# Expert tiles of 128 rows in place of pairs of 256 in a graph attention and expert kernel

## The chip, the cores and the metric

The kernel runs on one core of a Trainium2 chip. The metric is the device time of one execution in microseconds (us); the time before is the median of three runs. A profile is one further execution, recorded by the hardware profiler.

## The reference, cut to what matters

A graph attention layer over 6,250 nodes and 200,000 edges is followed by a feed-forward layer with 8 experts, of which every node uses 2. The change is in the second layer only:

```python
mu = jnp.mean(x, axis=-1, keepdims=True)
var = jnp.mean(jnp.square(x - mu), axis=-1, keepdims=True)
xn = (x - mu) * jax.lax.rsqrt(var + EPS) * gamma + beta
logits = jnp.einsum('bsd,de->bse', xn, Wr) + br
top_vals, top_idx = jax.lax.top_k(logits, K)          # K = 2 of E = 8
w = jax.nn.softmax(top_vals, axis=-1)
...
for e in range(E):
    h = jax.nn.gelu(jnp.einsum('bsd,dh->bsh', xn, W1[e]) + b1[e], approximate=False)   # 256 -> 512
    y_e = jnp.einsum('bsh,hd->bsd', h, W2[e]) + b2[e]                                  # 512 -> 256
    y = y + y_e * w_full[..., e, None]
```

The output is the layer's input plus `y`, for every node, in float32.

## The kernel before

Four phases run one after the other: `phase_prepare` (projections), `phase_attention` (the edges, most of the time), `phase_node` (output projection, normalised rows into `z_table`, `out` written with the layer's input, choice of experts) and `phase_experts`.

`phase_node` gives each of the 2 x 6,272 (row, expert) choices a place in `place_table`, one region of columns per expert. `map_places` (L1388) counts, from the totals, how many pairs of 128-row columns each expert fills (a pair is `PAIR` = 256 places) and writes `pair_bounds`, the first pair of each expert, and `expert_of`. The table is then read back into `core.places`: for each place the row's number and its weight. Places that hold nothing carry a row number out of bounds, which the indirect DMAs skip. There are `PAIRS` = 56 pairs, the most that can be needed; the last expert's loop runs over those left over.

`phase_experts` (L1537) then handles one pair `T` per turn, on four engines that meet at semaphores only:

- POOL (GpSimd) issues, in program order, `gather(T)` and `add(T - 3)`. `gather` (L1573) reads 2 x 128 rows of `z_table` by indirect DMA into the one buffer `rows`; it waits until the gathers before have landed (`rows_in`) and until TensorE has turned the pair before (`tp_done`). `add` (L1583) adds 2 x 128 rows of `y` into `out` by indirect DMA with accumulation; it waits until all earlier adds have landed (`added`), because two adds may hold the same row, and for each half until DVE has written it (`y_done`).
- TensorE (PE) turns the next pair (L1636, four transposes into `tp`), then multiplies with `w1` into four banks `hp` (L1651, 256 columns each; float32 is recorded as two passes per product) and with `w2` into one bank `yp` per half (L1659). Its loop is a hardware loop per expert, from `pair_bounds`; ahead of an expert it waits for that expert's weights.
- ACT applies gelu from `hp` to `hT` (L1674), four a pair, in the same loops; ahead of the first it waits for `yp_done`, since `hT` has one slot.
- DVE scales and shifts the turned rows into `xnT` (L1606, after the `hp` products of the pair before have read it), then for each half adds the bias from `yp` into `y` (L1620) and scales it by the row's weight (L1623). `y` has two slots of a pair; DVE waits for the add of two pairs before.
- SP loads the weights of experts 2 to 7, one after the other (`load_expert`).

Of the kernel before, what the change touches and what calls it, by code (L numbers as in the profile page):

```python
# [23 lines left out]
ALU = mybir.AluOpType  # L24
ACT = mybir.ActivationFunctionType
F32 = mybir.dt.float32
# [4 lines left out]
P = 128  # L31
# [33 lines left out]
PAIR = 2 * P  # L65

PAIRS = -(-(ROWS * TOP + EXPERTS * (PAIR - 1)) // PAIR)
PAIRS = PAIRS - 1 if ROWS * TOP + EXPERTS * (PAIR - 1) < PAIRS * PAIR else PAIRS
PLACES = 2 * PAIRS
# [7 lines left out]
REGION = 2 * -(-ROWS // PAIR)  # L77
COLUMNS = (EXPERTS - 1) * REGION + 2 * (PAIRS - EXPERTS + 1)
# [1052 lines left out]
def phase_node(nc, core, d):  # L1131
# [3 lines left out]
    with ExitStack() as st:  # L1135
# [17 lines left out]
        pair_i = sb("g_pair_i", [1, PAIRS], I32)  # L1153
# [4 lines left out]
        own_pair = sb("g_own_pair", [1, PAIRS], F32)  # L1158
# [21 lines left out]
        later = sb("g_later", [1, PAIRS, EXPERTS], F32)  # L1180
        expert = sb("g_expert", [1, PAIRS], F32)
        taken = sb("g_taken", [PLACES, P, 2], I32)
        ids = sb("g_ids", [PLACES, P], F32)
        gaps = sb("g_gaps", [PLACES, P], F32)
        lead = sb("g_lead", [P, 5, PLACES], F32)
# [35 lines left out]
        with nc.Block() as block:  # L1221
# [33 lines left out]
            def _(pool):  # L1255
# [5 lines left out]
                pool.iota(pair_i[:, :], pattern=[[1, PAIRS]], base=0, channel_multiplier=0).then_inc(iotas, 1)  # L1261

                for t in range(GROUPS_OF):
                    pool.wait_ge(placed, t + 1)
                    for n in range(FIRST_OF[t], LAST_OF[t] + 1):
                        for r in range(TOP):
# [7 lines left out]
                                        bass.IndirectOffsetOnAxis(ap=source_i[0:PLACES, 0:1], axis=0)  # L1274
# [3 lines left out]
            def _(dve):  # L1278
# [109 lines left out]
                def map_places():  # L1388
                    dve.wait_ge(count_done, 1)
                    then(dve.tensor_scalar(count_i[:, 0, :], pos_ps[0][:, 128:128 + EXPERTS], float(PAIR - 1), None, ALU.add))  # L1390
                    then(dve.tensor_scalar(count_i[:, 1, :], count_i[:, 0, :], PAIR.bit_length() - 1, None,
                                           ALU.arith_shift_right))
                    then(dve.tensor_scalar(pairs[:, 0, :], count_i[:, 1, :], 1.0, None, ALU.max))
                    dve.tensor_scalar(jump[:, 0, :], pairs[:, 0, :], -2.0, float(REGION), ALU.mult, ALU.add)
                    then(dve.tensor_tensor_scan(pairs[:, 1, :], core.ones[:, 0:EXPERTS], pairs[:, 0, :], 0.0, ALU.mult, ALU.add))
                    then(dve.tensor_scalar(jump[:, 1, :], pairs[:, 1, :], 2.0, own_column[:, 0:1], ALU.mult, ALU.is_le))
# [5 lines left out]
                    dve.memset(core.pair_bounds[:, EXPERTS:], PAIRS)  # L1402
                    dve.tensor_copy(core.pair_bounds[:, 1:EXPERTS], pairs[:, 1, 0:EXPERTS - 1])
                    then(dve.tensor_tensor(later[:, :, :],
                                           own_pair[:, :].unsqueeze(2).to_broadcast([1, PAIRS, EXPERTS]),
                                           pairs[0:1, 1, :].unsqueeze(1).to_broadcast([1, PAIRS, EXPERTS]), ALU.is_ge))
# [3 lines left out]
                def fill_places():  # L1410
# [3 lines left out]
                    then(dve.tensor_copy(lead[:, 0, :], o_tp[0][:, 0:PLACES]))  # L1414
# [3 lines left out]
                    dve.tensor_copy(core.places[:, :, 0], id_ps[:, 0:PLACES])  # L1418
# [74 lines left out]
            def _(pe):  # L1493
# [38 lines left out]
                pe.transpose(o_tp[0][:, 0:PLACES], gaps[:, :], core.ident[0:PLACES, 0:PLACES]).then_inc(gaps_tp, 1)  # L1532
                pe.wait_ge(ids_done, 1)
                pe.transpose(id_ps[:, 0:PLACES], ids[:, :], core.ident[0:PLACES, 0:PLACES]).then_inc(ids_tp, 1)


def phase_experts(nc, core, d):  # L1537

    with ExitStack() as st:
# [3 lines left out]
        xnT = sb("e_xnT", [P, KC, PAIR], F32)  # L1543
        hT = sb("e_hT", [P, HC, PAIR], F32)
        y = sb("e_y", [P, 2, 2, D], F32)
        tp = ps("e_tp", [P, KC, PAIR], F32)
        hp = [ps(f"e_hp{i}", [P, 512], F32) for i in range(HC)]
        yp = [ps(f"e_yp{i}", [P, 512], F32) for i in range(2)]
        zeroed, tp_done, xnT_done, hp_done, gelu_done, yp_done, y_done, added = (
            core.sem("e_" + n) for n in ("zeroed", "tp", "xnT", "hp", "gelu", "yp", "y", "added"))  # L1550
        yp_used = core.sem("e_yp_used")
        rows_in = core.sem("e_rows_in")

        with nc.Block() as block:
# [6 lines left out]
            def _(pool):  # L1561
# [190 lines left out]
```

## Time and profile before

| | us |
|---|---|
| median of three runs | 2944.03 (2941.22 to 2950.26) |
| the profiled execution | 2950.24 |
| its span, first to last instruction | 2948.4 |
| start of the expert phase (first gather issued) | 2514.9 |
| first and last add issued | 2540.1 and 2942.1 |

Times inside the profile count from the span's start. The span is 2948.4 us of the 2950.24. Engine names in the rows: PE is TensorE's matmul stream and PEld its weight loads, DVE is VectorE, ACT ScalarE, POOL GpSimd, SP SyncE. "Busy" leaves out waits, branches and the issuing of DMAs by SP; on POOL the issue of an indirect DMA is work of the engine and counts. "L1583" is a line of the kernel before. "To landing" runs from the start of the issuing instruction to the last of the semaphore's increments. "<-" names what ended a wait.

### The profile page before, as it was taken

The numbers are of one execution on the slowest core, as the hardware profiler recorded it, in microseconds if no ns is written. First come the engines' busy times: TensorE is split into PE (matmuls) and PEld (weight loads), VectorE is DVE, ScalarE is ACT, GpSimd is POOL, SyncE is SP. The second block draws the span as 40 slices with busy tenths as digits, with TensorE's granted clock in tenths as the row PEclk, the third lists the DMA queues.
The fourth block names the chain that finished last, engine by engine and source line by source line (L and its number), as shares of the span: only waits on it lengthen the run. The fifth ranks groups of instructions, "written<-read, shape, count | busy, mean of one in ns | idle before, by whom it ended". The sixth has DMA issues, their size and how long they took to land. (4 is left out here: it accounts for less than half of the span.)

```text
span 2948.4 us, 52790 instructions
## 1 busy us (share of the span) xinstructions
PE 2586.4 (88%) x12050; PEld 1989.5 (67%) x12050; DVE 2325.6 (79%) x5314; ACT 1946.7 (66%) x5970; POOL 2015.8 (68%) x2023
## 2 busy tenths in 40 slices
PE   8978999998999988989899889989898762799998
PEld 5546667766666766766667667767676441688887
DVE  7858999999999999999999999999997874233333
ACT  1148888888888888888888888888887332322222
POOL 2047777777777777777777777777777156577776
PEclk9989999999999999999999999999999976899999
DMA  5567777777777777777777777777778474544342
GB/s 176 104 203 211 213 212 212 214 211 213 213 211 213 212 213 212 211 213 212 212 213 213 211 214 212 212 213 213 212 213 183 92 156 91 136 68 68 65 66 38
DMA packets 241331, 529.27 MB, mean 180 GB/s; under 512 B 63826, under 2 KB 122052, under 8 KB 240805
## 3 DMA queue, kind: packets, MB, share of 16 engines
q0 software_dynamic: 158576, 464.36, 57.2%
q1 hardware_dynamic: 75813, 54.89, 7.7%
q10 hardware_dynamic: 6672, 6.95, 0.8%
q8 instruction: 105, 1.72, 0.2%
q14 instruction: 165, 1.35, 0.2%
HBM read 485.79 MB, written 43.90 MB: 180 GB/s over the span
## 5 line engine op out<-in xcount | busy, mean ns | idle before, releaser
L795 POOL DMA_INDIRECT a_kv_ring<-kv_table,a_meta x1664 | 1600.9, 962 | 624.9 <-issue 453.6
L977 PE MATMUL a_total<-a_kv_ring,a_onehot 128*128 128x264 f32 x3264 | 912.5, 402 | 143.2 <-DVE a_total L889 141.6
L951 PE MATMUL a_q_edge<-acc,a_onehotT 128*128 x3328 | 897.5, 393 | 35.7 <-DVE a_prod L811 19.5
L951 PEld LDWEIGHTS a_q_edge<-acc,a_onehotT 128*128 128x128 f32 x3328 | 589.0, 192 | 236.5 <-issue 172.6
L977 PEld LDWEIGHTS a_total<-a_kv_ring,a_onehot 128*128 128x128 f32 x3264 | 558.8, 191 | 254.9 <-DVE a_kv_ring L877 165.1
L811 DVE TENSOR_TENSOR a_prod<-a_q_edge,a_kv_ring 128x512 f32<-128x512 f32 x832 | 568.1, 683 | 185.6 <-DVE a_att L820 105.6
L1048 ACT ACTIVATE a_onehot<-iota_bf,a_meta 128x128 f32<-128x128 bf16 x1664 | 576.1, 402 | 10.7 <-DMA a_meta<-meta_table 10.7
L877 DVE TENSOR_TENSOR a_kv_ring<-a_p,a_kv_ring 128x512 f32<-128x512 f32 x832 | 564.1, 678 | 6.2 <-ACT a_p L1096 6.2
L820 DVE TENSOR_REDUCE a_att<-a_prod 128x16 f32<-128x512 f32 x832 | 558.1, 671 | 0.4
L1074 ACT COPY acc<-a_total 128x264 f32 x815 | 309.1, 379 | 348.1 <-PE a_total L977 311.5
L1058 ACT ACTIVATE a_onehot<-a_onehot,ones 128x256 f32<-128x256 f32 x832 | 434.4, 522 | 0.1
L1076 ACT ACTIVATE a_total<-a_total,keep 128x264 f32<-128x264 f32 x815 | 377.5, 463 | 0.0
L1032 ACT COPY a_onehotT<-a_tp 128x256 f32<-128x256 f32 x832 | 309.2, 372 | 37.1 <-PE a_tp L938 33.8
L938 PE MATMUL a_tp<-ident,a_onehot 128*128 128x128 f32 x1664 | 320.8, 275 | 2.6 <-ACT a_onehot L1058 2.6
L938 PEld LDWEIGHTS a_tp<-ident,a_onehot 128*128 128x128 f32 x1664 | 236.5, 142 | 89.6 <-ACT a_onehot L1058 3.7
L1674 ACT ACTIVATE e_hT<-e_hp,b 128x256 f32<-128x256 f32 x224 | 104.8, 474 | 268.4 <-PE e_hp L1651 268.2
L1606 DVE TENSOR_SCALAR e_xnT<-e_tp,gamma,beta 128x256 f32<-128x256 f32 x112 | 55.8, 540 | 190.6 <-PE e_hp L1651 181.3
L1583 POOL DMA_INDIRECT out<-e_y,places x112 | 180.1, 1608 | 37.3 <-issue 33.2
L1651 PE MATMUL e_hp<-e_xnT,w 128*128 128x256 f32 x896 | 204.9, 382 | 0.0
L1659 PE MATMUL e_yp<-w,e_hT 128*128 128x256 f32 x896 | 202.5, 379 | 0.0
L1659 PEld LDWEIGHTS e_yp<-w,e_hT 128*128 128x128 f32 x896 | 170.2, 190 | 23.1
L1573 POOL DMA_INDIRECT e_rows<-z_table,places x114 | 120.3, 1056 | 91.3 <-PE e_tp L1636 72.2
(285 smaller groups left out, 2194.4 us busy)
## 6 DMA issues: line engine op xcount, KB each, us to landing
a_kv_ring<-kv_table,a_meta POOLq DMA_INDIRECT x1664, 3.7
kv_table<-p_kv SPq DMA_DIRECT2D x49, 256.0 KB, 2.0
w<-in_W SPq DMA_DIRECT2D x16, 512.0 KB, 4.8
a_begins<-begins_table SPq DMA_DIRECT2D x104, 64.5 KB
n_x<-in_x SPq DMA_DIRECT2D x49, 128.0 KB, 4.8
out<-acc SPq DMA_DIRECT2D x49, 128.0 KB
z_table<-n_z SPq DMA_DIRECT2D x49, 128.0 KB, 4.8
p_x_t<-in_x ACTq DMA_DIRECT2D x6, 896.0 KB, 6.7
```

The costliest lines, as they stand in the source:

```text
L795: pool.indirect_dma_start(kv_ring[:, 2 * slot + u, :], None, d["kv_table"], bass.IndirectOffsetOnAxis(ap=meta[:, c, 2 * n + u:2 * n + u + ...
L811: dve.tensor_tensor(prod[:, n % 2, :].rearrange("p (u k) -> p u k", u=2), q_edge[slot % 3][:, :].rearrange("p (u k) -> p u k", u=2), kv_ri ...
L820: dve.tensor_reduce(att[:, c, n * 2 * HEADS:(n + 1) * 2 * HEADS], prod[:, n % 2, :].rearrange("p (g k) -> p g k", k=DH), X, ALU.add).then_ ...
L877: dve.tensor_tensor(v, p.unsqueeze(3).to_broadcast([P, 2, HEADS, DH]), v, ALU.mult).then_inc(pv_done, 1)
L938: mm = pe.transpose(tp[s % 2][:, u * P:(u + 1) * P], onehot[:, (c * STEPS + s) % RING_STEPS, u, :], core.ident[:, :])
L951: mm = pe.matmul(q_edge[(c * STEPS + s) % 3][:, u * D:(u + 1) * D], onehotT[:, s % 2, u, :], core.acc[:, bass.ds(blk * W + (W + HEADS), D) ...
L977: mm = pe.matmul(total[:, 0:W], onehot[:, slot, u, :], kv_ring[:, 2 * slot + u, D - HEADS:2 * D], start=False, stop=True, skip_group_check ...
L1032: act.copy(onehotT[:, s % 2, :, :], tp[s % 2][:, 0:2 * P].rearrange("p (u e) -> p u e", u=2)).then_inc(onehotT_done, 1)
L1048: ins = act.activation(onehot[:, slot, u, :], core.iota_bf[:, :], ACT.Abs, scale=-1.0, bias=receiver[:, u:u + 1])
L1058: act.activation(onehot[:, slot, :, :], onehot[:, slot, :, :], ACT.Relu, scale=-1.0, bias=core.ones[:, 0:1]).then_inc(onehot_done, 1)
L1076: act.activation(total[:, 0:W], total[:, 0:W], ACT.Copy, scale=core.keep[:, bass.ds(at(STEPS, n - LAG), 1)]).then_inc(kept, 1)
L1659: mm = pe.matmul(yp[half][:, 0:D], hT[:, c, half * P:(half + 1) * P], core.w2[:, e, c, :], start=(c == 0), stop=(c == HC - 1))
```

## The change

A turn of the expert phase covers one tile of 128 places in place of a pair of 256. `TILES_E` = (12,544 + 8 x 127) // 128 = 105 tiles replace 56 pairs, and `map_places` counts in tiles. `gather` and `add` issue one indirect DMA each; the adds run 4 turns behind the gathers. `rows` holds two tiles; DVE copies a tile into a new buffer `now` (`keep_rows`), from which TensorE transposes, and a gather waits for that copy. `y` has three slots of a tile. `yp` is one bank in place of two. On ACT the wait for `yp_done` moves ahead of the loop over `c`; on TensorE the waits on gelu ahead of the first product go, and those ahead of the second are two in place of four. In `phase_node` only sizes change (105 columns in place of 112 in the tables). The core of the diff:

```diff
@@ constants
-PAIRS = -(-(ROWS * TOP + EXPERTS * (PAIR - 1)) // PAIR)
...
-PLACES = 2 * PAIRS
+
+TILES_E = (ROWS * TOP + EXPERTS * (P - 1)) // P
...
-REGION = 2 * -(-ROWS // PAIR)
...
+REGION = -(-ROWS // P)
...
@@ phase_experts
 def phase_experts(nc, core, d):
+    AHEAD = 4
         rows = sb("e_rows", [P, 2, D], F32)
-        xnT = sb("e_xnT", [P, KC, PAIR], F32)
-        hT = sb("e_hT", [P, HC, PAIR], F32)
-        y = sb("e_y", [P, 2, 2, D], F32)
-        tp = ps("e_tp", [P, KC, PAIR], F32)
+        now = sb("e_now", [P, D], F32)
+        xnT = sb("e_xnT", [P, KC, P], F32)
+        hT = sb("e_hT", [P, HC, P], F32)
+        y = sb("e_y", [P, 3, D], F32)
+        tp = ps("e_tp", [P, 512], F32)
         hp = [ps(f"e_hp{i}", [P, 512], F32) for i in range(HC)]
-        yp = [ps(f"e_yp{i}", [P, 512], F32) for i in range(2)]
-        zeroed, tp_done, xnT_done, hp_done, gelu_done, yp_done, y_done, added = (
-            core.sem("e_" + n) for n in ("zeroed", "tp", "xnT", "hp", "gelu", "yp", "y", "added"))
-        yp_used = core.sem("e_yp_used")
+        yp = ps("e_yp", [P, 512], F32)
+        tp_done, xnT_done, hp_done, gelu_done, yp_done, y_done, added, yp_used, copied, zeroed = (
+            core.sem("e_" + n) for n in ("tp", "xnT", "hp", "gelu", "yp", "y", "added", "yp_used", "copied", "zeroed"))
                 def gather(T):
                     if T >= 1:
-                        pool.wait_ge(rows_in, 32 * T)
-                        pool.wait_ge(tp_done, T)
-                    at = 2 * T if T < PAIRS else 0
-                    for half in range(2):
-                        pool.indirect_dma_start(rows[:, half, :], None, d["z_table"],
-                                                bass.IndirectOffsetOnAxis(ap=places[:, at + half, 0:1], axis=0),
-                                                bounds_check=last_node, oob_is_err=False).then_inc(rows_in, 16)
+                        pool.wait_ge(rows_in, 16 * T)
+                    if T >= 2:
+                        pool.wait_ge(copied, T - 1)
+                    pool.indirect_dma_start(rows[:, T % 2, :], None, d["z_table"],
+                                            bass.IndirectOffsetOnAxis(ap=places[:, T, 0:1], axis=0),
+                                            bounds_check=last_node, oob_is_err=False).then_inc(rows_in, 16)
                 def add(T):
                     if T >= 1:
-                        pool.wait_ge(added, 32 * T)
-                    for half in range(2):
-                        pool.wait_ge(y_done, 2 * T + half + 1)
-                        pool.indirect_dma_start(d["out"],
-                                                bass.IndirectOffsetOnAxis(ap=places[:, 2 * T + half, 0:1], axis=0),
-                                                y[:, T % 2, half, :], None, bounds_check=last_node,
-                                                oob_is_err=False, compute_op=ALU.add).then_inc(added, 16)
-                for T in range(PAIRS + 3):
-                    if T <= PAIRS:
+                        pool.wait_ge(added, 16 * T)
+                    pool.wait_ge(y_done, T + 1)
+                    pool.indirect_dma_start(d["out"], bass.IndirectOffsetOnAxis(ap=places[:, T, 0:1], axis=0),
+                                            y[:, T % 3, :], None, bounds_check=last_node,
+                                            oob_is_err=False, compute_op=ALU.add).then_inc(added, 16)
+                for T in range(0, TILES_E + AHEAD):
+                    if T < TILES_E:
                         gather(T)
-                    if T >= 3:
-                        add(T - 3)
-                pool.wait_ge(added, 32 * PAIRS)
+                    if T >= AHEAD:
+                        add(T - AHEAD)
+                pool.wait_ge(added, 16 * TILES_E)
             def _(dve):
-                dve.sem_inc(yp_used, 2)
+                dve.sem_inc(yp_used, 1)
                 dve.wait_ge(core.b2_in, 16)
                 def turn(T):
                     if T >= 1:
                         dve.wait_ge(hp_done, HC * T)
                     for k in range(KC):
-                        ins = dve.tensor_scalar(xnT[:, k, :], tp[:, k, :], core.gamma[:, k:k + 1],
+                        ins = dve.tensor_scalar(xnT[:, k, :], tp[:, k * P:(k + 1) * P], core.gamma[:, k:k + 1],
                                                 core.beta[:, k:k + 1], ALU.mult, ALU.add)
                     ins.then_inc(xnT_done, 1)
+                def keep_rows(T):
+                    if T >= 1:
+                        dve.wait_ge(tp_done, T)
+                    dve.wait_ge(rows_in, 16 * (T + 1))
+                    dve.tensor_copy(now[:, :], rows[:, T % 2, :]).then_inc(copied, 1)
+                keep_rows(0)
                 turn(0)
-                for T in range(PAIRS):
-                    if T + 1 < PAIRS:
+                keep_rows(1)
+                keep_rows(2)
+                for T in range(TILES_E):
+                    if T + 1 < TILES_E:
                         turn(T + 1)
                     e = dve.value_load(core.expert_of[0:1, T:T + 1], min_val=0, max_val=EXPERTS - 1)
-                    for half in range(2):
-                        dve.wait_ge(yp_done, 2 * T + half + 2)
-                        if T >= 2:
-                            dve.wait_ge(added, 32 * (T - 1))
-                        row = y[:, T % 2, half, :]
-                        dve.tensor_tensor(row.unsqueeze(1), yp[half][:, 0:D].unsqueeze(1),
-                                          core.b2[:, bass.ds(e, 1), :], ALU.add).then_inc(yp_used, 1)
-                        dve.wait_ge(yp_used, 2 * T + half + 3)
-                        dve.tensor_scalar(row, row, places[:, 2 * T + half, 1:2].bitcast(F32), None, ALU.mult
-                                          ).then_inc(y_done, 1)
+                    dve.wait_ge(yp_done, T + 2)
+                    if T >= 3:
+                        dve.wait_ge(added, 16 * (T - 2))
+                    row = y[:, T % 3, :]
+                    dve.tensor_tensor(row.unsqueeze(1), yp[:, 0:D].unsqueeze(1),
+                                      core.b2[:, bass.ds(e, 1), :], ALU.add).then_inc(yp_used, 1)
+                    dve.wait_ge(yp_used, T + 2)
+                    dve.tensor_scalar(row, row, places[:, T, 1:2].bitcast(F32), None, ALU.mult).then_inc(y_done, 1)
+                    if T + 3 < TILES_E:
+                        keep_rows(T + 3)
+                    elif T + 3 == TILES_E:
+                        dve.sem_inc(copied, 1)
                 def turn(T):
-                    need(pe, rows_in, (T + 1) * 32)
+                    need(pe, copied, T + 1)
                     need(pe, xnT_done, T)
-                    for half in range(2):
-                        for k in range(KC):
-                            mm = pe.transpose(tp[:, k, half * P:(half + 1) * P], rows[:, half, k * P:(k + 1) * P],
-                                              core.ident[:, :])
+                    for k in range(KC):
+                        mm = pe.transpose(tp[:, k * P:(k + 1) * P], now[:, k * P:(k + 1) * P], core.ident[:, :])
                     mm.then_inc(tp_done, 1)
                 turn(0)
                 for e in range(EXPERTS):
                     pe.wait_ge(core.w_in, 32 * (e + 1))
                     with pe.Fori(lo, hi) as T:
                         turn(T + 1)
-                        pe.wait_ge(xnT_done, T + 1)
                         for c in range(HC):
-                            pe.wait_ge(gelu_done, T * HC + c + 1)
                             for k in range(KC):
-                                mm = pe.matmul(hp[c][:, 0:PAIR], core.w1[:, e, k, c * P:(c + 1) * P], xnT[:, k, :],
+                                mm = pe.matmul(hp[c][:, 0:P], core.w1[:, e, k, c * P:(c + 1) * P], xnT[:, k, :],
                                                start=(k == 0), stop=(k == KC - 1))
                             mm.then_inc(hp_done, 1)
-                        for half in range(2):
-                            pe.wait_ge(yp_used, T * 2 + half + 1)
-                            for c in range(HC):
-                                if half == 0:
-                                    pe.wait_ge(gelu_done, T * HC + c + 1 + HC)
-                                mm = pe.matmul(yp[half][:, 0:D], hT[:, c, half * P:(half + 1) * P],
-                                               core.w2[:, e, c, :], start=(c == 0), stop=(c == HC - 1))
-                            mm.then_inc(yp_done, 1)
+                        pe.wait_ge(yp_used, T + 1)
+                        for c in range(HC):
+                            if c % 2 == 0:
+                                pe.wait_ge(gelu_done, T * HC + c + 2)
+                            mm = pe.matmul(yp[:, 0:D], hT[:, c, :], core.w2[:, e, c, :], start=(c == 0),
+                                           stop=(c == HC - 1))
+                        mm.then_inc(yp_done, 1)
-                act.sem_inc(gelu_done, HC)
                 for e in range(EXPERTS):
                     with act.Fori(lo, hi) as T:
+                        act.wait_ge(yp_done, T + 1)
                         for c in range(HC):
                             act.wait_ge(hp_done, T * HC + c + 1)
-                            if c == 0:
-                                act.wait_ge(yp_done, T * 2 + 1)
-                            act.activation(hT[:, c, :], hp[c][:, 0:PAIR], ACT.Gelu,
+                            act.activation(hT[:, c, :], hp[c][:, 0:P], ACT.Gelu,
                                            bias=core.b1[:, e * HC + c:e * HC + c + 1]).then_inc(gelu_done, 1)
```

## Rows read from the trace of the kernel before

**Rows 1.** Windows: us, busy (count) of PE, PEld, DVE, ACT, POOL; clock; DMA
```profile
2514.00:2531.00 17.00, 6.02 (x18) 4.82 (x19) 0.99 (x2) 1.97 (x3) 6.62 (x7) 0.50 0.68 226
2546.00:2920.00 374.00, 374.00 (x1834) 329.44 (x1834) 130.15 (x306) 101.42 (x210) 271.65 (x204) 1.00 0.41 66
```

**Rows 2.** Chain that ended last, from 2480 us: shares of that window
```profile
by line: PE e_hp L1651 41.8%; PE e_yp L1659 40.9%; PE e_tp L1636 5.6%; DMA e_rows<-z_table,places 1.4%; issue 0.7%; POOL out L1583 0.7%; POOL e_rows L1573 0.4%; POOL e_rows L1563 0.1%; DVE e_y L1620 0.1%; DVE e_y L1623 0.1%; DVEq L1620 0.0%
```

**Rows 3.** Chain that ended last, one pair: start us, us, what
```profile
2926.03 3.46 PE e_hp L1651 x16
2929.48 3.45 PE e_yp L1659 x16
2932.94 0.44 PE e_tp L1636 x4
2933.37 3.46 PE e_hp L1651 x16
```

**Rows 4.** Costliest groups, 2546 to 2920: count, busy us, mean ns, idle before
```profile
L1651 PEld LDWEIGHTS e_hp<-e_xnT,w 128*128 128x128 f32 x814 | 150.7, 190 | 18.4
L1674 ACT ACTIVATE e_hT<-e_hp,b 128x256 f32<-128x256 f32 x205 | 96.1, 474 | 255.2 <-PE e_hp L1651 255.0
L1606 DVE TENSOR_SCALAR e_xnT<-e_tp,gamma,beta 128x256 f32<-128x256 f32 x102 | 50.8, 540 | 161.1 <-PE e_hp L1651 161.1
L1620 DVE TENSOR_TENSOR e_y<-e_yp,b 128x256 f32<-128x256 f32 x102 | 43.3, 425 | 79.8 <-PE e_yp L1659 57.2 <-DMA out<-e_y,places 22.6
```

**Rows 5.** Order of time, 2646 to 2662: start us, us, what [idle before]
```profile
2647.69 1.07 POOL L1573 DMA_INDIRECT e_rows<-z_table,places  x1 [1.09 <-PE e_tp L1636]
2649.07 1.04 POOL L1573 DMA_INDIRECT e_rows<-z_table,places  x1 [0.31 <-issue]
2650.42 1.63 POOL L1583 DMA_INDIRECT out<-e_y,places  x1 [0.30 <-issue]
2652.36 1.59 POOL L1583 DMA_INDIRECT out<-e_y,places  x1 [0.30 <-issue]
```

**Rows 6.** Line 1583, to landing: all 112; at 2650.42, 2931.50, 2942.14
```profile
DMA to landing us min/median/max: 2.7/3.8/6.5
DMA to landing us min/median/max: 3.8/3.8/3.8
DMA to landing us min/median/max: 3.1/3.1/3.1
DMA to landing us min/median/max: 2.7/2.7/2.7
```

**Rows 7.** Order of time, end of the program
```profile
2931.50 1.59 POOL L1583 DMA_INDIRECT out<-e_y,places  x1 [0.30 <-issue]
2934.84 1.57 POOL L1583 DMA_INDIRECT out<-e_y,places  x1 [1.75 <-DMA out<-e_y,places]
2942.14 1.55 POOL L1583 DMA_INDIRECT out<-e_y,places  x1 [0.30 <-issue]
```

**Rows 8.** Order of time, start of the expert phase
```profile
2514.93 1.05 POOL L1573 DMA_INDIRECT e_rows<-z_table,places  x1 [0.27 <-POOL e_rows L1563]
2516.28 1.02 POOL L1573 DMA_INDIRECT e_rows<-z_table,places  x1 [0.31 <-issue]
2519.92 1.12 PE L1636 MATMUL e_tp<-ident,e_rows 128*128 128x128 f32 x4 [11.52 <-DMA e_rows<-z_table,places]
2526.99 5.81 PE L1651 MATMUL e_hp<-e_xnT,w 128*128 128x256 f32 x16
2540.08 1.63 POOL L1583 DMA_INDIRECT out<-e_y,places  x1 [0.30 <-issue]
```

**Rows 9.** DMA issues, 2520 to 2940: count, KB each, us to landing
```profile
w<-in_W SPq DMA_DIRECT2D x9, 512.0 KB, 4.6
```

**Rows 10.** Costliest groups from 2480 us on: the table loads
```profile
L1674 ACT ACT_TABLE_LOAD x7 | 9.0, 1283 | 45.7 <-PE e_hp L1651 45.7
```

**Rows 11.** Tile e_y from 2520: count, ns min/median/max, first and last start
```profile
L1623 DVE TENSOR_SCALAR e_y<-e_y,places x112: 352/353/656, 2535.1 to 2940.8; 128x256 f32<-128x256 f32 x112
```

More of the change, by code:

```diff
@@ L1179, in phase_node @@
         source_i = sb("g_source_i", [P, 1], I32)
[L1180 to L1185, printed above, removed]
+        later = sb("g_later", [1, TILES_E, EXPERTS], F32)
+        expert = sb("g_expert", [1, TILES_E], F32)
+        taken = sb("g_taken", [TILES_E, P, 2], I32)
+        ids = sb("g_ids", [TILES_E, P], F32)
+        gaps = sb("g_gaps", [TILES_E, P], F32)
+        lead = sb("g_lead", [P, 5, TILES_E], F32)
         inv_bank = ps("n_inv_l", [P, 512], F32)
@@ L1389, in map_places @@
                     dve.wait_ge(count_done, 1)
-                    then(dve.tensor_scalar(count_i[:, 0, :], pos_ps[0][:, 128:128 + EXPERTS], float(PAIR - 1), None, ALU.add))
-                    then(dve.tensor_scalar(count_i[:, 1, :], count_i[:, 0, :], PAIR.bit_length() - 1, None,
+                    then(dve.tensor_scalar(count_i[:, 0, :], pos_ps[0][:, 128:128 + EXPERTS], float(P - 1), None, ALU.add))
+                    then(dve.tensor_scalar(count_i[:, 1, :], count_i[:, 0, :], P.bit_length() - 1, None,
                                            ALU.arith_shift_right))
                     then(dve.tensor_scalar(pairs[:, 0, :], count_i[:, 1, :], 1.0, None, ALU.max))
-                    dve.tensor_scalar(jump[:, 0, :], pairs[:, 0, :], -2.0, float(REGION), ALU.mult, ALU.add)
+                    dve.tensor_scalar(jump[:, 0, :], pairs[:, 0, :], -1.0, float(REGION), ALU.mult, ALU.add)
                     then(dve.tensor_tensor_scan(pairs[:, 1, :], core.ones[:, 0:EXPERTS], pairs[:, 0, :], 0.0, ALU.mult, ALU.add))
-                    then(dve.tensor_scalar(jump[:, 1, :], pairs[:, 1, :], 2.0, own_column[:, 0:1], ALU.mult, ALU.is_le))
+                    then(dve.tensor_scalar(jump[:, 1, :], pairs[:, 1, :], 1.0, own_column[:, 0:1], ALU.mult, ALU.is_le))
                     then(dve.tensor_tensor(jump[:, 2, :], jump[:, 0, :], jump[:, 1, :], ALU.mult))
@@ L1401, in map_places @@
                     dve.memset(core.pair_bounds[:, 0:1], 0)
[L1402 removed]
+                    dve.memset(core.pair_bounds[:, EXPERTS:], TILES_E)
                     dve.tensor_copy(core.pair_bounds[:, 1:EXPERTS], pairs[:, 1, 0:EXPERTS - 1])
                     then(dve.tensor_tensor(later[:, :, :],
[L1405 to L1406 removed]
+                                           own_pair[:, :].unsqueeze(2).to_broadcast([1, TILES_E, EXPERTS]),
+                                           pairs[0:1, 1, :].unsqueeze(1).to_broadcast([1, TILES_E, EXPERTS]), ALU.is_ge))
                     then(dve.tensor_reduce(expert[:, :], later[:, :, 0:EXPERTS - 1], X, ALU.add))
@@ L1413, in fill_places @@
                     dve.wait_ge(gaps_tp, 1)
-                    then(dve.tensor_copy(lead[:, 0, :], o_tp[0][:, 0:PLACES]))
+                    then(dve.tensor_copy(lead[:, 0, :], o_tp[0][:, 0:TILES_E]))
                     then(dve.tensor_scalar(lead[:, 1, :], lead[:, 0, :], -1.0, None, ALU.mult))
@@ L1417, in fill_places @@
                     dve.wait_ge(ids_tp, 1)
-                    dve.tensor_copy(core.places[:, :, 0], id_ps[:, 0:PLACES])
+                    dve.tensor_copy(core.places[:, :, 0], id_ps[:, 0:TILES_E])
                     then(dve.tensor_scalar(lead[:, 4, :], lead[:, 0, :], 0.0, None, ALU.is_le))
@@ L1531, in _ @@
                 pe.wait_ge(gaps_done, 1)
-                pe.transpose(o_tp[0][:, 0:PLACES], gaps[:, :], core.ident[0:PLACES, 0:PLACES]).then_inc(gaps_tp, 1)
+                pe.transpose(o_tp[0][:, 0:TILES_E], gaps[:, :], core.ident[0:TILES_E, 0:TILES_E]).then_inc(gaps_tp, 1)
                 pe.wait_ge(ids_done, 1)
-                pe.transpose(id_ps[:, 0:PLACES], ids[:, :], core.ident[0:PLACES, 0:PLACES]).then_inc(ids_tp, 1)
+                pe.transpose(id_ps[:, 0:TILES_E], ids[:, :], core.ident[0:TILES_E, 0:TILES_E]).then_inc(ids_tp, 1)
 def phase_experts(nc, core, d):
+    AHEAD = 4
     with ExitStack() as st:
@@ L1706, in build @@
         core.pair_bounds = sb("pair_bounds", [P, EXPERTS + 1], I32)
-        core.expert_of = sb("expert_of", [1, PAIRS], I32)
-        core.places = sb("places", [P, PLACES, 2], I32)
+        core.expert_of = sb("expert_of", [1, TILES_E], I32)
+        core.places = sb("places", [P, TILES_E, 2], I32)
         phase_node(nc, core, d)
```

20 lines of the change are left out of this document (9 added, 11 removed).

## Prediction

> **What bounds the kernel now.** I read the expert phase alone, since nothing before it is made shorter by the diff. The windows come first: from 2546 to 2920 us TensorE is busy for all of its 374 us, at the full clock, while POOL is busy for 272 us and DVE for 130 [rows 1]. The chain of waits agrees: from 2480 us on it is 41.8% first product, 40.9% second product and 5.6% transposes, and nearly nothing of DMA or POOL [rows 2]. One pair in that chain is 3.46 (hp) + 3.45 (yp) + 0.44 (four transposes), so the next pair starts 7.34 us later [rows 3]; 56 such pairs are 411 us. The reader should see there that TensorE sets the pace, and then look for what is hidden behind it, because the change makes every turn half as long and only some of the hidden things become half as long too.
>
> The hidden thing that matters is the add into `out`. POOL issues one in 1.63 us [rows 5], and it has landed 3.8 us after that issue began: that is the median of all 112 and the value of the one at 2650.42 [rows 6]. `add(T)` waits until everything added before has landed. In a pair, two adds go out 1.94 us apart (2650.42 and 2652.36) and POOL then waits once: 1.94 + 3.8 = 5.7 us in a turn of 7.34. The round trip is covered, with 1.6 us to spare.
>
> **The change, part by part.** *Fewer places to compute.* 112 half pairs become 105 tiles. The rows to be served stay 12,544 (49 blocks of 128, two experts each), which is 98 full tiles' worth; 7 of the 105 are emptiness.
>
> *TensorE's turn.* A tile has 2 transposes, 16 first-product passes over 128 columns in place of 256, and 8 second-product passes over 256. The transposes are passes of 128 columns with a weight load each: 0.44 / 4 = 0.11 us [rows 3]. Priced like them the turn is 0.22 + 16 x 0.11 + 3.45 / 2 = 3.7 us. The other bound is that a weight load of 190 ns [rows 4] no longer hides: 0.22 + 16 x 0.19 + 1.73 = 5.0 us. I take 3.7, because the nearest row, also 128 columns with a load each, shows 0.11.
>
> *ACT and DVE.* Four gelus cost at most 4 x 0.474 = 1.9 us a tile even if 128 columns were no cheaper than 256 [rows 4]. DVE has at most 2 x 0.54 + 0.43 [rows 4] + 0.35 [rows 11] and the new copy. The copy of 128x256 from SBUF to SBUF isn't in the trace; the scale on the same bytes takes 0.35 [rows 11], and half of that is the least I would believe. So DVE has 2.0 to 2.2 us a tile. Both fit under 3.7. The first expert's loop loads the gelu table in every turn: 7 loads of 1.28 us [rows 10] become about 14. Here ACT waits for `yp_done` ahead of the loop, so the load should run while TensorE is on hp: until 1.5 us, then four gelus of about 0.4, with the second product held until the second of them; TensorE's turn is then about 4.1 us in these 14. If the load still follows the hp wait it is about 4.8 us, 5 us more in all.
>
> *The adds, now one round trip per tile.* `add(T)` waits for `added >= 16*T`, so no two adds are ever in flight. A turn of this chain is the landing plus the time until POOL starts again. The landing is 3.8 for a full tile and 2.7 for an empty one [rows 6]. For the restart there is one bare case: the add at 2931.50 landed 3.1 us later, at 2934.60 [rows 6], and the next began at 2934.84 [rows 7]: 0.24; back-to-back issues cost 0.30 [rows 5]. I take 0.27. So a turn is 3.8 + 0.27 = 4.07 us, which is above TensorE's 3.7. Two tiles cost 8.1 us where a pair cost 7.34. That is the step on which the forecast rests: the wait that had been covered once per pair stands uncovered on every tile.
>
> Queued behind that waiting add on POOL is `gather(T+5)`. The gather in front of it costs 1.05 us of issue and fits in the add's flight: 1.6 + 0.3 + 1.05 + 0.3 = 3.25 us after the add began. So the gather doesn't lengthen the turn. But gathers now come at 4.07 us each, `keep_rows` on DVE waits for them with TensorE's next `xnT` queued behind it, and TensorE will idle some 0.4 us a tile. Three y slots put DVE's wait for `added` three turns back, so that isn't the late one.
>
> *The two ends.* Today the first add starts at 2540.08 [rows 8]. After the change five gathers stand ahead of it, each waiting for the one before. A gather took up to 3.6 us (2516.28 to the transposes at 2519.92 [rows 8]): 2514.9 + 4 x 3.6 + 1.05 + 0.3 = 2530.7. By TensorE's side: second gather in at 2522.1, hp in half of 5.8 us at the low clock that this stretch still has [rows 1, 8], yp in twice 1.73, 0.8 for DVE: 2529.3 and POOL's restart. So the gathers are the later, and the chain starts 9 us earlier, at 2531. Weight loads run until 2545: nine of them land 4.6 us after issue [rows 9], and the slowest add of today, among these, took 6.5 [rows 6]. I add 1.6 us to each of three adds, 5 us, bounds 0 and 8.
>
> **The sum.** 98 x 3.8 + 7 x 2.7 + 104 x 0.27 = 372.4 + 18.9 + 28.1 = 419.4 us, and 5 of contention. The last landing is at 2531 + 424.4 = 2955.4, against 2942.14 + 2.7 = 2944.8 today [rows 6, 7]. What follows it stays. The profiled execution took 2950.24 us (span 2948.4), so it would take 2960.8; the median of the three runs, 2944.0, lies 6 us lower, and with the same shift of 10.6 it becomes 2954.6. I say 2955.
>
> The term decides finely: 0.1 us of landing or restart is 10 us. A landing of 3.7 with a restart of 0.24 and no contention gives 2937; 3.9 with 0.30 gives 2968.
>
> **Rivals.** *TensorE stays the bound, faster.* If a lone add lands and restarts within 3.7 us, the turn is TensorE's: 105 x 3.7 = 388.5 against 411, an end 22 us earlier with table loads (+6) and the earlier start (-4) nearly cancelling: 2922 us. Landings of 2.7 exist, but for empty adds. Against it stands the add at 2650.42, which had no other add in flight when issued and still took 3.8.
> The Trainium skill, DMA: Bandwidth & Descriptors (Anatomy of one DMA, the GpSimd path), fits a DMA issued from GpSimd as 2.0 us plus bytes over 436 GB/s, an estimate of 2.3 us for the 128 KB here. Taken as the whole round trip that would make this rival win; taken from the end of the issue it gives 3.9. The trace, 3.8 of which 1.63 is issue, sides with the second reading.
>
> *The issue itself gets longer, slower still.* `keep_rows` falls, in the steady order, just behind a gather's landing, while POOL issues an add. One scale of 353 ns took 656 when it met an add's issue at the end [rows 11], so the two can hold each other up. If each copy costs POOL its 0.2 to 0.3 us, the turn is 4.3 and the time about 2980. Against it: adds issued beside DVE's other work take 1.63 and 1.59, with hardly a difference.
> The Trainium skill, SBUF — State Buffer (Who interferes with whom), says that a VectorE copy of fp32 within SBUF can lock GpSimd out of the port with which it writes descriptors. No row here holds such a copy beside an issue.
>
> *TensorE's first product doesn't halve.* At 5.0 us a tile, 105 x 5.0 = 525, and the time is about 3055. The transposes' 0.11 us speaks against it, and so does nothing else; it is the far tail. A fall of the clock from idle gaps of 0.4 us would look alike; the full clock holds at present with no gap at all [rows 1].
>
> **Chances.** The add chain at about 4.07: 0.74. TensorE's turn at 3.7: 0.12. Longer issue: 0.10. No halving, or low clock: 0.04. A measurement of this kernel can tell 0.3%, about 8.8 us, from no change. Of the likeliest case's spread, 2937 to 2968, some three tenths lies under 2952.9; so within 0.3%: 0.22; faster: 0.12; slower: 0.66. The range, 2938 to 2978, leaves out the faster rival and the far tail.
>
> **What would show it.** Right: adds on POOL about 4.07 us apart, their idle ended by the add's own landing, TensorE some 90% busy with gaps that end at `e_now`, first add near 2531. Wrong: adds 3.7 apart with POOL waiting for DVE's `e_y` (first rival); issues of 1.8 us or more (second); hp passes at 0.19 us (third). A landing of a lone add that differs from 3.8 by 0.1 moves the result by 10 us in its direction.

## The result and the profile after

The changed kernel takes 2966.94 us (median of five runs, 2963.44 to 2969.72). The kernel before, run beside it, takes 2947.36. The ratio is 1.0076, 95% interval 1.0065 to 1.0088: slower by 19.6 us. The forecast was 2955 with a range of 2938 to 2978, and slower the likeliest. The profiled execution took 2969.61 us, its span 2967.8, against 2950.24 and 2948.4 before; the +19.4 between those two executions is what the steps below account for.

The same views as before, of the changed kernel. The windows, 2550 to 2950 us (length, busy time and count of PE, PEld, DVE, ACT, POOL; granted clock; DMA share and GB/s), and the chain that ended last, from 2480 us on:

```profile
2550.00:2950.00 400.00, 384.34 (x2559) 336.66 (x2558) 185.97 (x490) 151.60 (x400) 257.03 (x195) 1.00 0.38 61
```

```profile
by line: issue 50.3%; POOL e_rows L1570 21.3%; POOL out L1579 15.6%; DMA e_rows<-z_table,places 3.9%; DMA out<-e_y,places 0.6%; POOLq L1569 0.3%; POOL e_rows L1561 0.1%; POOLq L1578 0.0%; POOLq L1560 0.0%; POOLq L1218 0.0%
```

TensorE, which had not a gap in [rows 1], now stands still for 15.7 of 400 us, at the same full clock. The chain has moved over entirely: hp, yp and the transposes, 88% of it in [rows 2], are gone from it, and it runs along POOL. Its large "issue" part is time for which this view names no releaser; the groups name it. Costliest groups of the same stretch (count, busy us, mean ns, idle before and what ended it):

```profile
L1579 POOL DMA_INDIRECT out<-e_y,places x98 | 156.0, 1592 | 113.4 <-DMA out<-e_y,places 113.4
L1570 POOL DMA_INDIRECT e_rows<-z_table,places x97 | 101.9, 1051 | 29.9 <-issue 29.4 <-DMA e_rows<-z_table,places 0.5
L1610 DVE COPY e_now<-e_rows 128x256 f32<-128x256 f32 x97 | 43.3, 447 | 172.4 <-DMA e_rows<-z_table,places 172.3
L1642 PEld LDWEIGHTS e_tp<-ident,e_now 128*128 128x128 f32 x198 | 21.9, 141 | 46.1 <-DVE e_xnT L1601 42.7 <-issue 0.8
```

All 98 adds wait for the landing of the add before, 1.16 us each on top of their 1.59 us of issue. Before, the same wait came to 2.1 us in the whole phase, twice (us, times; line 1583 of the kernel before):

```profile
  DMA out<-e_y,places: 2.1, 2
```

The rows of DVE's copy and of the transposes' weight loads are the queue behind it: DVE's copy waits for a gather that POOL could only issue after the add, and TensorE's transposes wait for `xnT`, which stands behind that copy on DVE. Two adds and what lies between them that matters here, in order of time (start us, us, what, idle before; rows of the same stretch are left out):

```profile
2702.09 1.59 POOL L1579 DMA_INDIRECT out<-e_y,places  x1 [1.04 <-DMA out<-e_y,places]
2703.98 1.05 POOL L1570 DMA_INDIRECT e_rows<-z_table,places  x1 [0.30 <-issue]
2704.24 1.95 PE L1654 MATMUL e_hp<-e_xnT,w 128*128 128x128 f32 x16
2706.02 1.89 PE L1661 MATMUL e_yp<-w,e_hT 128*128 128x256 f32 x8
2706.09 1.59 POOL L1579 DMA_INDIRECT out<-e_y,places  x1 [1.06 <-DMA out<-e_y,places]
2706.95 0.33 DVE L1610 COPY e_now<-e_rows 128x256 f32<-128x256 f32 x1 [1.82 <-DMA e_rows<-z_table,places]
2707.20 0.71 DVE L1601 TENSOR_SCALAR e_xnT<-e_tp,gamma,beta 128x128 f32<-128x128 f32 x2
2707.97 0.20 PEld L1642 LDWEIGHTS e_tp<-ident,e_now 128*128 128x128 f32 x2 [0.45 <-DVE e_xnT L1601]
```

Add to add is 4.00 us here. Within the add's flight POOL issues the gather (2703.98 to 2705.03), then waits 1.06 us. Compare [rows 5]: there a second add left 0.3 us after the first, with no wait for it.

The start of the phase, then the last adds, and the landing time over all 105:

```profile
2511.27 1.08 POOL L1570 DMA_INDIRECT e_rows<-z_table,places  x1 [0.28 <-POOL e_rows L1561]
2516.08 1.02 POOL L1570 DMA_INDIRECT e_rows<-z_table,places  x1 [3.74 <-DMA e_rows<-z_table,places]
...
2532.79 1.76 POOL L1579 DMA_INDIRECT out<-e_y,places  x1 [0.30 <-issue]
...
2538.05 1.67 POOL L1579 DMA_INDIRECT out<-e_y,places  x1 [0.30 <-issue]
```

```profile
2952.45 1.55 POOL L1579 DMA_INDIRECT out<-e_y,places  x1 [2.39 <-DMA out<-e_y,places]
2955.43 1.55 POOL L1579 DMA_INDIRECT out<-e_y,places  x1 [1.43 <-DMA out<-e_y,places]
2958.42 1.55 POOL L1579 DMA_INDIRECT out<-e_y,places  x1 [1.43 <-DMA out<-e_y,places]
```

```profile
DMA to landing us min/median/max: 2.7/3.8/4.4
```

From the first add to the last landing (2958.42 + 2.7 = 2961.1) is 428.3 us. The 104 turns in it take 2958.42 - 2532.79 = 425.6, so 4.09 us each. The last three adds, of empty tiles, follow each other in 2.98.

### The profile page after: what moved, and what is told of

Its sections match the earlier page's. It is cut to its first block and busy times, and to the rows that moved or that the text cites. A ratio compares the mean times of both kernels' runs of the same rounds, so it can differ in the third digit from the quotient of the medians.

```text
span 2967.8 us, 55218 instructions
## 1 busy us (share of the span) xinstructions
PE 2587.9 (87%) x12762; PEld 1988.9 (67%) x12762; DVE 2381.2 (80%) x5503; ACT 1999.2 (67%) x6173; POOL 1986.6 (67%) x2007
## 5 line engine op out<-in xcount | busy, mean ns | idle before, releaser
L1045 ACT ACTIVATE a_onehot<-iota_bf,a_meta 128x128 f32<-128x128 bf16 x1664 | 576.0, 402 | 10.6 <-DMA a_meta<-meta_table 10.6
L1674 ACT ACTIVATE e_hT<-e_hp,b 128x128 f32<-128x128 f32 x420 | 150.9, 367 | 250.3 <-PE e_hp L1654 227.8
L1579 POOL DMA_INDIRECT out<-e_y,places x105 | 167.4, 1594 | 120.6 <-DMA out<-e_y,places 119.7
L1654 PE MATMUL e_hp<-e_xnT,w 128*128 128x128 f32 x1680 | 206.4, 276 | 0.0
L1610 DVE COPY e_now<-e_rows 128x256 f32<-128x256 f32 x105 | 45.7, 436 | 199.6 <-DMA e_rows<-z_table,places 199.5
L1654 PEld LDWEIGHTS e_hp<-e_xnT,w 128*128 128x128 f32 x1680 | 197.5, 193 | 0.0
L1661 PEld LDWEIGHTS e_yp<-w,e_hT 128*128 128x128 f32 x840 | 152.1, 191 | 19.0 <-ACT e_hT L1674 2.6
```

Of the source, the lines that this page charges most:

```text
L1045: ins = act.activation(onehot[:, slot, u, :], core.iota_bf[:, :], ACT.Abs, scale=-1.0, bias=receiver[:, u:u + 1])
L1654: mm = pe.matmul(hp[c][:, 0:P], core.w1[:, e, k, c * P:(c + 1) * P], xnT[:, k, :], start=(k == 0), stop=(k == KC - 1))
L1661: mm = pe.matmul(yp[:, 0:D], hT[:, c, :], core.w2[:, e, c, :], start=(c == 0), stop=(c == HC - 1))
```

## The experiments

The main theory: one add at a time, each with its whole round trip, sets the pace. The rivals: the issue itself is slowed by DVE's copies; the first product or the weight loads on TensorE hold the turn; the loss lies at the ends of the phase.

**Two adds in flight in the changed kernel** (e1_two_in_flight). An add waits for the add of two tiles before, by two semaphores in turn; DVE's wait and the closing one follow suit, and the memset ahead of the first gather, whose semaphore is taken for this, signals `y_done` instead.

```diff
+        landed = (added, zeroed)
-                    if T >= 1:
-                        pool.wait_ge(added, 16 * T)
+                    if T >= 2:
+                        pool.wait_ge(landed[T % 2], 16 * (T // 2))
...
-                                            oob_is_err=False, compute_op=ALU.add).then_inc(added, 16)
+                                            oob_is_err=False, compute_op=ALU.add).then_inc(landed[T % 2], 16)
```

> The changed kernel, with two adds in flight: an add waits for the add two tiles before it, no longer for the one just before. Nothing else is touched. If the round trip of the add sets the pace (4.09 us a tile in the changed kernel's trace), the pace goes over to TensorE, 3.7 us a tile after the first expert's 14 tiles: about 90 x 0.37 = 33 us less, 2935 us (2926 to 2944), and POOL's idle time ahead of an add is then ended by DVE. If what sets the pace is TensorE with its gaps, DVE's copy, or the gathers, the time stays at 2967.

Measured: 2943.12 us, ratio to the kernel before 0.9981 (0.9969 to 0.9993). It is 24 us faster than the changed kernel. Its windows, POOL's group for the adds (2600 to 2900 us) and the starts of three turns on TensorE:

```profile
2600.00:2900.00 300.00, 296.57 (x2058) 274.56 (x2057) 144.28 (x396) 116.44 (x318) 209.01 (x159) 1.00 0.42 67
```

```profile
L1580 POOL DMA_INDIRECT out<-e_y,places x80 | 127.2, 1589 | 66.7 <-DVE e_now L1612 54.5 <-issue 9.9 <-DVE e_y L1629 2.4
```

```profile
2742.22 0.38 PE L1644 MATMUL e_tp<-ident,e_now 128*128 128x128 f32 x2
2745.95 0.38 PE L1644 MATMUL e_tp<-ident,e_now 128*128 128x128 f32 x2
2749.68 0.38 PE L1644 MATMUL e_tp<-ident,e_now 128*128 128x128 f32 x2
```

With the round trip covered again TensorE has its turn of 3.73 us, and POOL waits for DVE, no longer for the landing of an add. That shows the round trip to be what costs, and that the first product does halve. It is 8 us above what I expected. The first expert's 14 tiles, at 4.07 us for ACT's table loads, were in that sum. It left out TensorE's step from one expert to the next, an idle time for which the view names no releaser:

```profile
2631.59 0.38 PE L1644 MATMUL e_tp<-ident,e_now 128*128 128x128 f32 x2
2636.03 0.44 PE L1644 MATMUL e_tp<-ident,e_now 128*128 128x128 f32 x2 [0.55 <-issue]
```

Seven turns, one ahead of each later expert, take 4.45 to 4.58 us in place of 3.73, some 5 us. The first add also comes 23.2 us after the first gather, where it was 21.5. This version relies on the data. Two neighbouring adds touch the same row only where one expert's last tile meets the next one's first; here the former holds late nodes and the latter early ones, but nothing in the code makes that so.

**One add at a time in the pairs** (e2_pairs_serial): the second add of a pair waits for the first.

```diff
-                    if T >= 1:
-                        pool.wait_ge(added, 32 * T)
                     for half in range(2):
+                        if T >= 1 or half:
+                            pool.wait_ge(added, 32 * T + 16 * half)
```

> The kernel before, pairs of 256 and all, with one edit: the second add of a pair waits until the first has landed. If an uncovered round trip per 128 rows is what the change cost, a pair takes 2 x 4.09 = 8.18 us in place of 7.34, and the time rises by 53 x 0.84 less some us for empty halves and an earlier start: about 2987 us (2978 to 2994), more than the changed kernel itself. If the cost lies in the smaller tiles, the copy or the single bank, the time stays at 2947.

Measured: 3024.67 us, ratio 1.0266 (1.025 to 1.0282). The direction holds, the size does not: 38 us more than expected. POOL in order of time:

```profile
2708.34 1.59 POOL L1583 DMA_INDIRECT out<-e_y,places  x1 [2.56 <-DMA out<-e_y,places]
2710.23 1.08 POOL L1573 DMA_INDIRECT e_rows<-z_table,places  x1 [0.30 <-issue]
2711.61 1.04 POOL L1573 DMA_INDIRECT e_rows<-z_table,places  x1 [0.31 <-issue]
2712.96 1.63 POOL L1583 DMA_INDIRECT out<-e_y,places  x1 [0.30 <-issue]
2717.14 1.59 POOL L1583 DMA_INDIRECT out<-e_y,places  x1 [2.55 <-DMA out<-e_y,places]
```

The pair's turn is 8.80 us = 4.18 + 4.62. The first add has nothing to do beneath its flight; the second has both gathers, and they are longer than it: 1.59 + 0.30 + 1.08 + 0.30 + 1.04 + 0.31 = 4.62, so the next add is late by POOL's own work. I had taken both turns for round trips.

**The same with one gather between every two adds** (e8_pairs_serial_mixed), the order that the changed kernel has. `add` is split into halves like `gather`, its wait is e2's, and the loop becomes:

```diff
-                    if T <= PAIRS:
-                        gather(T)
-                    if T >= 3:
-                        add(T - 3)
+                    for half in range(2):
+                        if T <= PAIRS:
+                            gather(T, half)
+                        if T >= 3:
+                            add(T - 3, half)
```

> The kernel before with a wait between the two adds of a pair, as in the earlier run that took 3025 us, and with POOL's order changed to gather, add, gather, add. In that run a pair took 8.8 us: 4.62 from the second add to the next pair's first, in which two gathers stood. If those two gathers were the excess over 2 x 4.09, a pair takes 8.2 us here: 56 x 0.6 = 34 us less, 2990 us (2984 to 2998). If the excess has another cause, 3025 again.

Measured: 2991.29 us, ratio 1.0152 (1.0137 to 1.0168), as expected. Three of its adds:

```profile
2700.89 1.59 POOL L1581 DMA_INDIRECT out<-e_y,places  x1 [0.85 <-DMA out<-e_y,places]
2705.00 1.59 POOL L1581 DMA_INDIRECT out<-e_y,places  x1 [1.17 <-DMA out<-e_y,places]
2708.96 1.59 POOL L1581 DMA_INDIRECT out<-e_y,places  x1 [0.78 <-DMA out<-e_y,places]
```

So the serial adds alone, put into the kernel before, cost 46 us with the changed kernel's turn of about 4.0 us; the tiles with their seven turns fewer and their earlier start take some of it back.

**A second copy on DVE** (e3_copy_twice), into a buffer that nobody reads:

```diff
+                    dve.tensor_copy(spare[:, :], rows[:, T % 2, :])
                     dve.tensor_copy(now[:, :], rows[:, T % 2, :]).then_inc(copied, 1)
```

> The changed kernel with DVE's copy of a tile done twice, the first time into a spare buffer. If the round trip of the add alone sets the pace, DVE has room for 0.3 to 0.4 us more a tile behind it: 0 to 3 us more, 2967 to 2970. If the copies hold POOL up while it issues adds, issues get longer than 1.59 us and the time grows by up to 105 x 0.3 = 30 us; if DVE is on the path in another way, by 30 to 40 us.

Measured: 2969.5 us, ratio 1.0072 (1.0056 to 1.0089), the changed kernel's within the intervals. Groups of 2550 to 2950 us:

```profile
L1580 POOL DMA_INDIRECT out<-e_y,places x98 | 156.0, 1592 | 112.2 <-DMA out<-e_y,places 111.9 <-issue 0.3
L1611 DVE COPY e_spare<-e_rows 128x256 f32<-128x256 f32 x97 | 41.1, 424 | 138.4 <-DMA e_rows<-z_table,places 138.0 <-issue 0.3
L1612 DVE COPY e_now<-e_rows 128x256 f32<-128x256 f32 x97 | 28.1, 289 | 0.0
```

The add's issue stays at 1592 ns with twice the copies. Of the two equal copies the first takes 424 ns and the second 289. Most of the first start 0.6 to 0.8 us after an add's issue began, most of the second 1.0 us or later into the same issue, and those take 274. The rival of the longer issue falls: here the copies get longer and POOL's issue does not.

**All weights loaded ahead** (e4_weights_early): one expert's after every fifth block of the node phase, none during the experts.

```diff
-                    if n in (28, 34):
-                        load_expert(sp, core, d, 0 if n == 28 else 1)
+                    if n % 5 == 4 and n // 5 < EXPERTS:
+                        load_expert(sp, core, d, n // 5)
...
-                for e in range(2, EXPERTS):
-                    load_expert(sp, core, d, e)
```

> The changed kernel with the weights of all eight experts loaded during the node phase, one every five blocks, so that none is in flight while the first gathers and adds go out. If the loads are what made the first five gathers 5 us apart and the first two turns of the adds 5.2 us, gathers come 3.2 us apart, the first add comes 13 us after the first gather in place of 21.5, and the two turns give back 2 us: about 10 us less, 2957 (2952 to 2962), with the upper end if the node phase gets longer by the loads. If the start is slow of itself, no change: 2967.

Measured: 2958.76 us, ratio 1.0039 (1.0024 to 1.0054), 8 us under the changed kernel. Its start:

```profile
2507.92 1.08 POOL L1565 DMA_INDIRECT e_rows<-z_table,places  x1 [0.28 <-POOL e_rows L1556]
2511.11 1.02 POOL L1565 DMA_INDIRECT e_rows<-z_table,places  x1 [2.11 <-DMA e_rows<-z_table,places]
...
2521.56 1.65 POOL L1574 DMA_INDIRECT out<-e_y,places  x1 [0.30 <-DVE e_now L1605]
...
2525.86 1.59 POOL L1574 DMA_INDIRECT out<-e_y,places  x1 [1.30 <-DMA out<-e_y,places]
```

The first add comes 13.6 us after the first gather, where it came after 21.5, and the next one 4.30 us later, where it was 5.26. So the weights, which share the DMA engines with the five gathers, held up the start by about 8 us.

**The same in the pairs** (e7_pairs_weights_early), with the same edit to the kernel before.

> The kernel before, in pairs, with the weights of all experts loaded in the node phase. There TensorE sets the pace and two gathers go out together, so fewer round trips stand ahead of the first product: at most 3 to 5 us less, 2943 (2940 to 2947). If early weights are worth the 8 us of the changed kernel here too, 2939, and that part of the change's cost was there before.

Measured: 2945.33 us, ratio 1.0 (0.9991 to 1.0009). Nothing: in the pairs the first add is not what the end hangs on, TensorE is.

**Both together** (e5_two_and_early), e1's edit and e4's.

> The changed kernel with both edits that gave something alone: two adds in flight (24 us less) and the weights of all experts loaded in the node phase (8 us less). If the start and the pace are separate terms, the two add up: 2967 - 24 - 8 = 2935 us (2929 to 2940), under the kernel before. If the late weights were hidden once TensorE sets the pace, 2943 as with two in flight alone.

Measured: 2935.07 us, ratio 0.9971 (0.996 to 0.9982): the two add up, as expected.

**And the gelu table loaded ahead of the loops** (e6_gelu_first):

```diff
+                act.activation(warm[:, :], core.b1[:, 0:1], ACT.Gelu)
                 for e in range(EXPERTS):
```

> As with two in flight and early weights, and one gelu of a single column on ACT ahead of the loops, so that the first expert's loop need not load the gelu table in each of its 14 turns. With two adds in flight these turns are 4.07 us where the others are 3.73: if the table load makes the difference, it is gone and 14 x 0.34 = 5 us with it, 2930 us; if the load is placed in the loop all the same, no change against the run without the gelu.

Measured: 2928.86 us, ratio 0.995 (0.9936 to 0.9964), the fastest version here, with e1's reliance on the data. The table loads of the phase, in e5 and then in this kernel:

```profile
L1671 ACT ACT_TABLE_LOAD x14 | 18.0, 1283 | 27.0 <-PE e_yp L1658 21.0 <-issue 6.0
```

```profile
L1665 ACT ACT_TABLE_LOAD x1 | 1.3, 1283 | 4.7 <-PEq L1218 4.7
```

Fourteen loads become one, TensorE's turn in these tiles goes from 4.07 to 3.73 us, and 6 us go. In the changed kernel itself the loads look hidden, since the adds of its first tiles are no further apart than the rest; no run took them away there.

**Eight empty tiles more** (e9_eight_empty), 113 turns, to price an empty turn:

```diff
-TILES_E = (ROWS * TOP + EXPERTS * (P - 1)) // P
+TILES_E = (ROWS * TOP + EXPERTS * (P - 1)) // P + 8
```

> The changed kernel with 8 empty tiles more, 113 in place of 105, so that POOL issues as many indirect DMAs in its last two phases as in the kernel before. Two readings. The price of an empty tile: the chain of adds shows 2.98 us between the last empty ones (landing 2.7 and restart), so 8 x 2.98 = 24 us more, 2991 us (2987 to 2995); if TensorE set the pace there, 8 x 3.73 = 30 us, 2997. The wait of POOL after the last add has landed: 6.25 us in the changed kernel, 3.15 in the kernel before. If the count of issued DMAs sets it, it is 3.15 here and the time 3 us less; if not, 6.25 again.

Measured: 2997.37 us, ratio 1.0178 (1.0161 to 1.0195): the upper of the two expectations by its time, but not by its trace.

```profile
2961.13 1.05 POOL L1570 DMA_INDIRECT e_rows<-z_table,places  x1 [0.31 <-issue]
2962.48 1.59 POOL L1579 DMA_INDIRECT out<-e_y,places  x1 [0.30 <-issue]
2964.37 1.05 POOL L1570 DMA_INDIRECT e_rows<-z_table,places  x1 [0.30 <-issue]
2965.73 1.59 POOL L1579 DMA_INDIRECT out<-e_y,places  x1 [0.30 <-issue]
...
2993.78 1.55 POOL L1579 DMA_INDIRECT out<-e_y,places  x1 [3.51 <-issue]
```

While gathers still go out, an empty turn is POOL's two issues, 1.05 + 0.30 + 1.59 + 0.30 = 3.25 us, since the landing of 2.7 is covered by them. TensorE comes next, with 3.73 for a late turn. Of the 3.51 us ahead of the last add, DVE's last row of `e_y` (ready at 2991.69) takes the first 1.4; the other 2.1 remain unexplained. Between the two profiled executions the chain of adds, first to last, is 28 us longer, inside the two readings. The phase also starts 7.2 us later, which belongs to the phases before it, so the time alone doesn't tell the two apart. As for the second question, the span ends 3.5 us after the last landing, 3 us sooner than in the changed kernel.

## Why the prediction was right, and where its size was off

*The step it rested on held.* The add's turn, forecast at 4.07, is 4.09 over all turns, POOL's idle time ends at the add's own landing, and the gaps on TensorE are there, though they end at `xnT` and not, as I said, at `e_now`. TensorE is 96% busy, where I said some 90; its rows run to modelled ends, and by e1 the work itself is 3.73 of 4.09 us, 91%. e1 takes the wait away without touching the work and gets the time back; e8 puts it into the kernel before and loses what the changed kernel loses. The first rival needed a landing and restart within 3.7 us. Its turn was priced rightly, for e1 shows 3.73, but not its time: where TensorE does set the pace, in e1, the kernel takes 2943 us and not 2922, for it had no term for gathers slowed by the weight loads, for the steps between experts or for a later end.

*The lone add lands in 3.8.* As [rows 6] had it. The Trainium skill, DMA: Bandwidth & Descriptors (Anatomy of one DMA, the GpSimd path), gave an estimate of 2.3 us for these bytes; with the 1.59 of issue ahead of it that makes 3.9, and the measured 3.8 again sides with counting it from the end of the issue.

*The smaller rivals.* hp's sixteen passes at 128 columns take 1.78 us to the start of yp (2704.24 to 2706.02; the 1.95 of its row counts the last pass to its modelled end), the 0.11 each that was taken from the transposes [rows 3], at a clock that stayed at 1.00 in spite of the gaps. The issue stayed at 1.59 us. The Trainium skill, SBUF — State Buffer (Who interferes with whom), has whichever of GpSimd and a VectorE copy in a two-port mode issues first keep the shared ports for its whole instruction, while the other waits. Here POOL's issue comes first and keeps its 1.59 us, and the copy is what gets longer, as that says; but not for the whole instruction, for e3's second copy, inside the same issue, mostly takes 274 ns where the first takes 424 on average.

*The size.* Forecast +10.6 us between profiled executions, measured +19.4. The working falls short in three terms:

| term | forecast | measured | difference |
|---|---|---|---|
| first add, in the span | 2531 | 2532.79 | +1.8 |
| first add to last landing | 424.4 | 428.3 | +3.9 |
| last landing to the end of the span | 3.56 (as before) | 6.7 | +3.1 |

*The start.* I priced a gather at 3.6 us by the one that was first to land [rows 8]; with the weights under way they came 4.8 to 5.2 us apart. Four of them are 5.8 us more than forecast: from the first gather it is 21.5 us, not 16.1. Only 1.8 of it appears, by luck: the phase itself began 3.7 us earlier in this execution. With the changed kernel's node phase its start lies between 2511.1 (e3) and 2516.3 (e1), so a few us of any one execution belong to the earlier phases. The weights were in my sum, but on the wrong item: I charged 5 us to three adds, of which they took about 2, and nothing to the gathers. e4 settles this one.

*The chain.* Its 104 restarts were right: 0.27 us each but for the first two, about 1.1, which stood behind a slow gather, and three of 0.39 to 0.45. The landings were too cheap by 6.5 us. Full tiles averaged 3.844 where I used the rounded 3.8, 4.5 us over 102 tiles. And I let emptiness pay in proportion to rows, seven tiles' worth at 2.7. Only the three wholly empty tiles land in 2.7; the other four tiles' worth is spread over the experts' eight last tiles, which hold 16 to 117 rows (counted from the 1 KB packets of each add) and land in 3.14 to 3.77 us. They save 2.4 us where I had 4.4. Less the 2.8 us of contention charged too much, and with 0.3 for the three slower restarts, this is the +3.9.

*The end.* "What follows it stays" failed. The span ends 6.7 us after the last landing, against 3.56 (2944.84 to 2948.4). In e9 it is 3000.0 - 2996.5 = 3.5 again. The kernel before, e2, e7, e8 and e9 issue 226 indirect DMAs in the phase and end 3.5 to 3.6 us after the last landing; the six versions with 105 tiles issue 210 and end 6.7 to 6.9 after it. The difference lies in one instruction of POOL at the end of the phase's block, first in the kernel before, then in the changed one:

```profile
L1554 POOLq DRAIN  x1: 3150/3150/3150, 2945.1 to 2945.1; - x1
L1552 POOLq DRAIN  x1: 6253/6253/6253, 2961.3 to 2961.3; - x1
```

Why it takes longer is open. The count of 226 goes with the short one in e9 too, but e9 also has eight turns more, and no run varied that number by itself.

*The covers that I named.* ACT's table load ran ahead of the hp wait, as argued, and its 14 turns are 4.07 on TensorE (seen in e1), where 4.1 was said; the gather fits inside the add's flight, as argued, and e2 shows what happens when two must.

## What to carry to other kernels

A wait that is covered once per unit of work comes due once per unit, so halving the unit doubles how often it must be covered: divide each hidden round trip by the new turn before believing that all of it halves. Where a chain repeats a hundred times, read its link to two decimals from the trace; a rounded median cost some 4 us here. What cured it was a second transfer in flight, which needs a reason why neighbours share no row, and keeping bulk loads away from the first gathers.

## What the hardware showed that I had not expected

- The price of an indirect add rises steeply with its first rows and then hardly at all: 2.7 us to landing with no row in bounds, 3.14 with 16 rows, 3.2 to 3.3 with 22 and 23, 3.7 to 3.8 with 67 to 117, and 3.84 with 128 (changed kernel).
- A DVE copy of 128x256 takes 274 ns, as a median, with no issue of POOL beside it (e1), and as much when it starts 1.0 us or later into an add's issue (e3's second copy). When it starts 0.6 to 0.8 us into that issue it takes some 480 to 490 on average (up to 622), while the issue stays at 1.59 us.
- A table load inside ACT's hardware loop is repeated in every turn of the first expert, 14 times 1.28 us, and one activation of the same kind ahead of the loops ends that (e6).
- The time from the last landing to the end of the span was 3.5 to 3.6 us in the five kernels with 226 indirect DMAs in the phase and 6.7 to 6.9 in the six with 210; POOL's DRAIN holds the difference, and what makes it longer wasn't found.
